# VectorE's low part of a weight part moves behind the sum of the next part

**Profile.** The page is one execution under the profiler, slowest core; times in us unless marked ns, Lnnn a source line. Parts: engine busy times, 40 slices in busy tenths (PEclk is TensorE's granted clock), DMA queues, the critical chain, the costliest instruction groups (busy, mean ns, idle before and its releaser), DMA issues.

```text
span 1725.7 us, 22743 instructions
## 1 busy us (share of the span) xinstructions
PE 1660.9 (96%) x8002; PEld 1336.6 (77%) x8002; DVE 1055.0 (61%) x1993; ACT 649.1 (38%) x937; POOL 442.6 (26%) x377
## 2 busy tenths in 40 slices
PE   6999999999999999999789999999799999999998
PEld 5788888888888888888666676666577788878886
DVE  6434444435555555556677777777767676776733
ACT  2434343333333333322334455555433333433321
POOL 4111111100000000000366777773223122211200
PEclk9999999999999999999879999999799999999999
DMA  6224332333333333323140000002445456555321
GB/s 257 110 98 146 116 109 109 119 122 119 113 110 114 113 107 119 122 97 106 47 156 25 1 1 1 1 1 104 153 162 205 148 194 220 177 178 192 131 92 61
DMA packets 72688, 196.57 MB, mean 114 GB/s; under 512 B 8834, under 2 KB 17026, under 8 KB 72322
## 3 DMA queue, kind: packets, MB, share of 16 engines
q1 hardware_dynamic: 51842, 125.92, 21.7%
q10 hardware_dynamic: 20736, 69.22, 10.1%
HBM read 122.75 MB, written 72.35 MB: 113 GB/s over the span
## 4 chain that ended last, share of the span: by engine, by line
PE 83%; DVE 6%; issue 4%; DMA 3%; ACT 2%; POOL 1%; ACTq 0%; SPq 0%; POOLq 0%; DVEq 0%
PE ps L680 19%; PE ps L682 18%; PE ps L681 18%; PE ps L887 6%; PE ps L694 3%; PE ps L829 3%; PE ps L787 2%; PE ps L835 2%; PE ps L879 1%; PE ps L878 1%; PE ps L877 1%; DMA x_in<-x_scratch 1%; PE ps L855 1%; PE ps L736 1%; DMA x_scratch<-cx 1%
## 5 line engine op out<-in xcount | busy, mean ns | idle before, releaser
L680 PE MATMUL ps<-wall_x,x_hi 128*128 128x512 f32 x1008 | 399.3, 396 | 9.5 <-DVE wall_x L1411 3.7
L682 PE MATMUL ps<-wall_x,x_lo 128*128 128x512 f32 x1008 | 394.4, 391 | 0.0
L681 PE MATMUL ps<-wall_x,x_hi 128*128 128x512 f32 x1008 | 394.3, 391 | 0.0
L2052 POOL TENSOR_TENSOR rstd<-var_eps,minus_half 128x1 f32<-128x1 f32 x96 | 80.1, 834 | 894.4 <-DVE minus_mean L1446 894.4
L1437 DVE BATCH_NORM_STATS2 stats<-row 128x6 f32<-128x512 f32 x192 | 133.0, 694 | 176.0 <-ACT row L1096 171.6
L680 PEld LDWEIGHTS ps<-wall_x,x_hi 128*128 128x128 f32 x1008 | 190.3, 189 | 51.9 <-issue 10.2
L682 PEld LDWEIGHTS ps<-wall_x,x_lo 128*128 128x128 f32 x1008 | 190.2, 189 | 40.4
L681 PEld LDWEIGHTS ps<-wall_x,x_hi 128*128 128x128 f32 x1008 | 190.3, 189 | 37.8
L680 PE MATMUL ps<-wall_y,x_hi 128*128 128x512 f32 x512 | 202.4, 395 | 0.0
L682 PE MATMUL ps<-wall_y,x_lo 128*128 128x512 f32 x512 | 199.6, 390 | 0.0
L681 PE MATMUL ps<-wall_y,x_hi 128*128 128x512 f32 x512 | 199.4, 390 | 0.0
(11 more groups left out here) (259 smaller groups left out, 2832.1 us busy)
## 6 DMA issues: line engine op xcount, KB each, us to landing
x_scratch<-row ACTq DMA_DIRECT2D x64, 512.0 KB, 2.7
x_in<-x_scratch SPq DMA_DIRECT2D x64, 512.0 KB, 3.7
w_first<-in_w_t SPq DMA_DIRECT2D x64, 256.0 KB, 2.9
out<-row ACTq DMA_DIRECT2D x32, 512.0 KB, 2.6
x_in<-in_x_t SPq DMA_DIRECT2D x29, 512.0 KB, 3.4
cx<-x_scratch SPq DMA_DIRECT2D x24, 512.0 KB, 4.2
x_scratch<-cx ACTq DMA_DIRECT2D x24, 512.0 KB, 3.6
w_in<-in_w_t SPq DMA_DIRECT2D x32, 256.0 KB, 2.7
```

The lines of the kernel that those rows point to most:

```text
L680: pe.matmul(bank, hi[:, k], wall[:, k, 0, cols], start=(k == 0), stop=False)
L681: pe.matmul(bank, hi[:, k], wall[:, k, 1, cols], start=False, stop=False)
L682: return pe.matmul(bank, lo[:, k], wall[:, k, 0, cols], start=False, stop=(k == KC - 1))
L2052: pool.tensor_tensor(rstd[:, i:i + 1], var_eps[:, i:i + 1], minus_half[:, 0:1], ALU.pow)\
```

**Old kernel.**

| | before |
|---|---|
| time, median of 3 runs | 1727.88 us (1727.61 to 1728.69) |
| profiled execution: its time, its span | 1727.89 us, 1725.7 us |
| TensorE matmuls busy | 1660.9 us, 96% of the span |
| VectorE busy | 1055.0 us, 61% |
| ScalarE busy | 649.1 us, 38% |
| GpSimd busy | 442.6 us, 26% |
| chain that ended last, TensorE's share | 83% |
| last layer: from, to | about 1238 us to the end |

**Task.**

```python
x_q = x[:, Q_START:Q_END, :]
q = x_q.mean(axis=1)
logits = q @ router_W.T + router_b
routing = jax.nn.softmax(logits, axis=-1)
base = x @ W.T + b
t = jnp.einsum('bsd,erd->bser', x, A)
lora = jnp.einsum('bser,eor,be->bso', t, B, routing) * SCALING
...
x = _layernorm(x + _L1_ffn_ref(...), axis=-1)
```

**Modification.** In the last layer's `build_parts` of VectorE, the low part of an even part is issued after the sum of the odd part that follows it, instead of ahead of it. In the pair stage, part 2 is built ahead of the first half of a residual (an add and its statistics) and part 3 behind it, so there the low part of part 2 also comes behind that half. The other engines' orders stay.

```diff
             def build_parts(n, parts):
                 for i in parts:
                     weight_sum(n + i)
-                    if i % 2 == 0:
-                        weight_lo(n + i)
+                    if i % 2:
+                        weight_lo(n + i - 1)
```

**Forecast.** TensorE was taken to set the pace, with time to gain only from its waits for weight parts. Gains of 2.0 us and 2.2 us summed to 4.2 us, giving 1723.7 us, range 1721.2 to 1726.8 us.

**After the run.** The edit hardly moved the run time (-0.38%).

| | before | after |
|---|---|---|
| time, median of 8 runs | 1728.04 us (1727.03 to 1729.65) | 1722.71 us (1720.60 to 1724.54) |
| ratio of the times, 95% interval | | 0.9962 (0.9951 to 0.9973) |
| profiled execution: time, span | 1727.89 us, 1725.7 us | 1723.15 us, 1720.9 us |
| TensorE busy | 1660.9 us | 1659.3 us |
| VectorE busy | 1055.0 us | 1051.5 us |

The kernel is 5.3 us faster by the medians and 4.7 us by the two profiled executions. To find where, it helps to have marks that both traces share. TensorE turns each tile (eight transposes, L694) at a fixed place of its order, and the turnings of tiles 1, 3, 8 and 9 of the last layer bound the two stretches in question: the pair stage lies between the first two, step 7 of the first batch between the last two.

What follows compares the result with a forecast made beforehand.

Steps and rivals of the forecast that it cites:

- The place and the sum: Last layer: gains in the pair stage and after 1262 us, 4.2 us together, staying to the end.
- 2.0 us from the pair stage: Pair stage: gain kept from 3.1 us of stalls that should mostly go, after allowing for new waits.
- 2.2 us from the step that builds all 16 parts: After 1262 us: 2.2 us of TensorE's 2.8 us wait for weight sums should go, mainly where 16 parts are built.
- the wait for ScalarE, 0.7 us for each pair: VectorE's wait at each even part: filled by the next sum, making a pair cost some 0.7 us less.
- The three stalls behind odd sums: Pair stage: TensorE stalls of 0.94, 1.14 and 1.04 us, 3.1 us in all, should mostly go.
- the stall ahead of part 2's product: Pair stage: part 2's low part, behind a residual half and sum 3, opens a new stall of about 0.7 us.
- The other side: Pair stage: eight even low parts each 0.69 us late, 5.5 us, less 2.2 us: 1731.2 us; no separate chance given.
- the wait for a load that I had expected from part 8 on: Pair stage: parts from 8 on may then wait for their loads; no separate size given.

**Why the prediction was right, and where it was not.**

The main cause, stated outright: VectorE handed its sums over too late in both places where TensorE waits for weight parts. These are the pair stage, in which two tiles are multiplied with the first batch's parts as they are built, and step 7 of the first batch, in which all 16 parts of the second are built. In the pair stage the odd sum, and behind it GpSimd's low part of the odd part, came behind VectorE's low part of the even one (a low part is the sum less its rounding); in step 7 a pair of parts held VectorE longer (3.18 to 3.51 us) than TensorE (2.8 us). The reorder mended both. With the new order in the pair stage alone that stage took 39.80 us instead of 42.32 us, and the kernel 1724.88 us beside 1728.27 us; with it in the later batches alone, step 7 of the first batch took 25.34 us instead of 28.48 us, and the kernel 1725.49 us.

**The place and the sum held.** I had 2.0 us from the pair stage and 2.2 us from the step that builds all 16 parts, 4.2 us to the end. The traces give 2.55 and 2.75 us, 5.3 us in all. Behind step 7 the lead shrank by 0.6 us, which is not clear of the scatter there, so the gain stayed as I had said. The predicted 1723.7 us met 1722.71 us, in part by luck: both terms were near for reasons that I had partly wrong.

**The step that failed is the mechanism of step 7.** I put its gain down to the wait for ScalarE, 0.7 us for each pair, that the odd sum now fills. But with the new order and that wait put back on each even part, step 7 still took 25.88 us, against 25.73 us with the change and 28.48 us before. Either of two things cures it. A pair cost VectorE 3.18 to 3.51 us before: the wait of 0.70 us, and a hold of 0.27 to 0.59 us of its subtraction for the low part, which ran into GpSimd's, beside the work itself. Without the hold but with the wait it costs 2.92 us, and TensorE's 2.8 us is nearly met. The change takes out the wait, and shifts the hold to the short add of the identity (up to 1.39 us for 0.28 us of work); two of the four stalls that TensorE keeps in step 7, 0.93 and 0.35 us, come right behind such held adds. With the wait's time filled by an idle instruction and the hold still on the identity add in half of the step, it took 27.02 us. A kernel with neither the wait nor the hold was not run.

The Trainium skill, page "SBUF — State Buffer", section "SBUF: two separate sides", says that VectorE and GpSimd share a port pair that one of them locks for a whole instruction, and that a VectorE operation with two SBUF inputs takes part in this against a GpSimd operation that reads SBUF. The traces agree: subtractions and adds with both operands in SBUF end 0.55 and 0.15 us after GpSimd's end when they meet it, and the sums that read a PSUM bank keep their 0.69 us.

**In the pair stage the reasoning was sounder, and its terms too small.** The three stalls behind odd sums that I named, 0.94, 1.14 and 1.04 us, went. Three that I had left out went as well: 0.70 us for the sum of part 2 (part 1's sum came 1.3 us sooner, ScalarE rounded it ahead of tile 1 instead of holding up that tile's rounding, and so part 2's sum came sooner), and 0.26 and 0.53 us for GpSimd's low parts after 1262 us. That is 4.6 us where I had counted 3.1 us. On the other side, the stall ahead of part 2's product, for which I had set 0.7 us, grew by 1.12 us (0.48 to 1.60 us), because I counted one instruction of lateness while the residual half (an add and its statistics) and the sum of part 3 both stand ahead of the low part. With 0.64 us ahead of part 6's product and 0.27 us for the sum of part 4 that side came to 2.0 us, where the 2.0 us I kept left room for 1.1 us. The two errors nearly cancelled. Part 2's stall is worth its price: with part 2's low part put back alone, the 0.94 and 1.14 us returned and the stage took 40.72 us instead of 39.77 us.

With the wait for ScalarE put back and the new order kept, the stalls behind odd sums stayed away too, so they went by the order and not by the hidden wait. That stage still took 41.09 us instead of 39.77 us: in its trace TensorE stood 2.39 us ahead of part 2's product, and then ran from 1250.9 to 1253.7 us at a granted clock of 0.50 (1.2 GHz), which cost 1.4 us, where the changed kernel was granted 1.00 (2.4 GHz).

**The rows of waits understated step 7.** TensorE's listed waits for weight sums fell by 1.2 us (2.8 to 1.6 us), the step by 2.75 us. A stall costs TensorE more than the row's idle time, which counts from the modelled end of the matmul ahead, and short stalls have no row. One before shows it:

```profile
1374.86 0.40 PE L682 MATMUL ps<-wall_x,x_lo 128*128 128x512 f32 x1
1375.92 0.50 PE L743 MATMUL ps<-b_hi,a_hi 128*128 128x512 f32 x1 [0.66 <-DVE w_in L1470]
1376.25 0.40 PE L744 MATMUL ps<-b_lo,a_hi 128*128 128x512 f32 x1
```

Starts are 0.23 us apart in an unbroken run; here they are 1.06 and 0.33 us apart, 0.93 us late in all for an idle time of 0.66 us. Added up in this way over step 7, the late starts come to 5.3 us before (eight stalls) and 2.8 us after (four), which is 2.5 of the 2.75 us. They also fit the pair's cost: where a pair held VectorE for 3.18 us TensorE lost 0.40 us to each, where it held it for 3.51 us 0.75 us, which is about what these exceed TensorE's 2.8 us by. My 2.2 us was near only because I took most of a list that was too short: luck.

**The other side did not come.** I had feared that every even low part would reach TensorE 0.69 us late, for 5.5 us. Only two even parts of the pair stage held TensorE longer than before: part 2, whose stall grew by 1.12 us, and part 6, with a new one of 0.64 us. The latter is the wait for a load that I had expected from part 8 on: VectorE waited for part 7's load with part 6's low part behind it.

**What to carry to other kernels.**

When an engine waits for another's result in the middle of a loop, issue the next independent piece of work there; but then look at what the shift makes coincide, since moving an instruction by one place can also move it in or out of another engine's way. To learn whether a reorder gains by the wait it hides or by the order itself, put the wait back and keep the order: it is one line, and here it showed that the order was enough to take the stalls behind odd sums away. Then look at what the remaining time is made of before you put it down to the wait: here it was a stretch at half the clock. Measure a stretch between marks that both traces share, not by the rows of waits.

**What the runs showed of the hardware.**

A VectorE instruction with both operands in SBUF that meets a GpSimd subtraction is held until that ends: a 128x512 subtraction took up to 1.28 us instead of 0.69 us, and a 128x128 add 1.39 us instead of 0.28 us. A sum with one operand in a PSUM bank (0.69 us) and a statistics instruction (0.69 us, at 1369.00 us of the changed kernel, inside GpSimd's 1368.32 to 1369.61 us) were not held.

TensorE restarts slowly from a short wait: behind the first matmul of 128x512 the next one follows after 0.33 us instead of 0.23 us, in nearly every stall of step 7.

Behind one long stall TensorE's clock was lower for a while. With the old wait put back in the new order, TensorE stood 2.39 us in the pair stage, started again with matmuls 0.23 us apart, and then had a granted clock of 0.50 (1.2 GHz) from 1250.9 to 1253.7 us, with matmuls 0.43 us apart. Behind a stall of 1.60 us at the same place the changed kernel kept 1.00 (2.4 GHz).
